# Banded layers ordered by a timetable with eight places per tile, masks apart from scores

**Trace summary.** One profiled execution on the slowest core, in us unless ns is written; L12 is line 12 of the kernel. 1 busy time (PEld: TensorE's weight loads), 2 busy tenths in 40 slices (PEclk: granted clock), 3 DMA queues, 4 the chain that ended last, 5 costly groups with the idle time before them and its releaser, 6 DMA issues.

```text
span 366.6 us, 6038 instructions; the slowest of 8 cores (362.9 to 366.6 us)
## 1 busy us (share of the span) xinstructions
PE 303.2 (83%) x2231; PEld 168.6 (46%) x2231; DVE 232.1 (63%) x627; ACT 177.6 (48%) x357; POOL 93.3 (25%) x98
## 2 busy tenths in 40 slices
PE   0898889999999999999999978575878967776882
PEld 0674445534444444444433434344756634455642
DVE  3832753386898888898800578868334985765333
ACT  1633042114088778877875034665263661766210
POOL 1712257080000000000000117536220566263000
PEclk9999999999999999999999999899689996997867
DMA  7994000001320000000000011100000111000000
GB/s 200 309 323 162 0 1 3 1 0 34 105 79 0 3 0 2 2 0 3 2 0 2 1 25 34 29 2 16 2 0 2 29 29 31 14 2 2 1 14 15
DMA packets 7085, 13.53 MB, mean 37 GB/s; under 512 B 1952, under 2 KB 3104, under 8 KB 6928
## 3 DMA queue, kind: packets, MB, share of 16 engines
q1 hardware_dynamic: 6624, 12.58, 12.1%
q10 hardware_dynamic: 432, 0.57, 0.5%
HBM read 9.08 MB, written 0.26 MB: 25 GB/s over the span
## 4 chain that ended last, share of the span: by engine, by line
PE 56%; DVE 14%; ACT 10%; issue 10%; DVEq 4%; POOL 2%; POOLq 2%; DMA 1%; ACTq 0%
PE ps L1412 9%; PE ps L1374 7%; PE ps L1235 7%; PE ps L1400 4%; ACT l_p L765 4%; PE ps L1504 3%; PE ps L1599 3%; PE ps L1573 3%; PE ps L1319 3%; PE ps L1545 2%; PE ps L1533 2%; PE ps L1332 2%; POOLq L479 2%; PE ps L1421 1%; ACT arena L663 1%
## 5 line engine op out<-in xcount | busy, mean ns | idle before, releaser
L1000 DVE TENSOR_REDUCE mx<-ps 128x1 fp32r<-128x512 f32 x128 | 80.7, 686 | 12.0 <-PE ps L1374 11.7
L663 ACT ACTIVATE arena<-ps 128x512 f32<-128x512 f32 x128 | 69.7, 598 | 18.8 <-PE ps L1400 17.0
L1235 PE MATMUL ps<-calm 128*128 128x512 bf16 x223 | 61.0, 392 | 0.7 <-DVE ln_ve L830 0.7
L516 POOL TENSOR_TENSOR ln_rs<-ln_ve,small 128x2 f32<-128x2 f32 (+1 forms) x10 | 8.3, 825 | 182.8 <-DVE ln_ve L830 136.3
L1412 PE MATMUL ps<-arena,v_aug 128*32 128x256 f32 x512 | 40.3, 390 | 3.2 <-ACT oT L694 3.2
L765 ACT ACTIVATE l_p<-ps,l_nb,l_sc 128x128 f32<-128x128 f32 x64 | 23.4, 468 | 25.3 <-DVE l_nb L1135 25.2
L1235 PEld LDWEIGHTS ps<-calm 128*128 128x128 bf16 x223 | 19.9, 102 | 30.0 <-issue 12.8
L1374 PE MATMUL ps<-kk,q_max 32*128 32x512 f32 x128 | 33.2, 494 | 0.0
L548 POOL TENSOR_TENSOR rn<-ssq,small 128x8 f32<-128x8 f32 x16 | 26.0, 1641 | 20.8 <-DVE ssq L1090 20.8
L1504 PE MATMUL ps<-wqkv_sb,hT 128*128 128x512 f32 x48 | 27.0, 648 | 3.2 <-ACT hT L705 1.8
L1400 PE MATMUL ps<-q_exp,kk 32*128 32x512 f32 x128 | 27.3, 407 | 0.0
(11 more groups left out here) (240 smaller groups left out, 507.6 us busy)
## 6 DMA issues: line engine op xcount, KB each, us to landing
arena<-x SPq DMA_DIRECT2D x4, 448.0 KB, 9.5
arena<-arena SPq DMA_DIRECT2D x14, 128.0 KB, 2.3
wqkv_sb<-wqkv SPq DMA_DIRECT2D x1, 1536.0 KB, 16.2
kk<-near SPq DMA_DIRECT2D x14, 64.0 KB, 2.1
fw_sb<-fw SPq DMA_DIRECT2D x1, 682.0 KB, 15.4
wa_sb<-ew_a SPq DMA_DIRECT2D x1, 640.0 KB, 10.0
wd_sb<-ew_d SPq DMA_DIRECT2D x1, 640.0 KB, 12.0
arena<-c_rot SPq DMA_DIRECT2D x1, 512.0 KB, 11.4
```

Source lines behind the costliest of these rows:

```text
L663: act.activation(prob[:, w % 3, 2 * jp + i, :], ps[:, exp_bank(m), :], ACT.Exp, scale=HD ** -0.5).then_inc(s_exp, 1)
L1000: dve.tensor_reduce(mx[:, s % 2, qt, c:c + 1], ps[:, 3 + n % 3, :], AX.X, ALU.max, negate=True).then_inc(s_amax, 1)
L1235: pe.matmul(ps[:, bank, :], calm[:, 0:P], calm[:, :], start=True, stop=True)
```

**Old kernel.**

| | before |
|---|---|
| median of 3 runs, us | 369.24 (367.92 to 369.90) |
| the profiled execution's own time, us | 368.12 |
| span of its slowest core, us | 366.6 (cores 362.9 to 366.6) |
| busy: TensorE, VectorE, ScalarE, GpSimd | 303.2, 232.1, 177.6, 93.3 us |
| shares of the chain that ended last | PE 56%, DVE 14%, ACT 10%, issue 10% |
| mean granted clock, cores 0 to 7 | 0.96 six times, 0.957, 0.947 |

**Task.**

```python
def _layer(x, wqkv, qs, ksc, wo, lg, lb, w1, b1, w2, b2):
    h = shift_token(x)                       # upper 64 columns come from the row before
    q, k, v = split(h @ wqkv)                # 8 heads of 64
    q, k = l2norm(q) * qs, l2norm(k) * ksc
    q, k = rotary_xpos(q, k)
    o = local_attention(q, k, v)             # window 64: own block and the one before, masked, softmax
    x = x + o @ wo
    h = layernorm(shift_token(x)) * lg + lb
    a, g = split(h @ w1 + b1)                # 341 hidden columns each
    return x + (a * gelu(g)) @ w2 + b2
...
for l in range(2): x = _layer(x, ...)
x = x_before + _layernorm(x)
```

**Modification.** A tile now has eight places, and every operation of a tile has an offset of its own in the tables AT (per tile) and HALF_AT (per half of the feed-forward part); a layer begins 67 places after the one before. The order in which an engine's loop names the operations of one place also changes. Masks are issued apart from scores; the squares of q and of k are apart; the bias of the feed-forward part is added apart from the down product; the last norm is in three parts. The output product always uses bank 7, where it was bank 1 for tiles 0 and 1. Matmuls that only keep TensorE occupied ("stir") are fewer in the fill of the first layer, and one is added ahead of each first transpose of probabilities.

```diff
-        TILE = 4
-        PROJECT = -2 * TILE
-        TURN = PROJECT + 5
-        PROBS = 2
-        WEIGH = TILE
-        OUTPUT = TILE + 2
-        HALF_START = (2 * TILE + 3, 4 * TILE + 3)
-        HALF_FF = (HALF_START[0] + 2, HALF_START[1] + 2)
-        LEAD, LATE = 1 - PROJECT, -3
-        LAST = HALF_FF[1] + 6
-        LAYER_SLOTS = 28
+        TILE = 8
+        AT = dict(project_k=-19, project_q=-16, project_v=-12, turn_k=-8, turn_q=-8, mask=-7, scores=-6, probs0=2,
+                  probs1=4, weigh=7, output=8,
+                  squares_k=-14, squares_q=-13, values=-2, copy_k=-5, copy_q=-4, exps0=-1, exps1=1, copy_probs0=6,
+                  copy_probs1=6, heads=9,
+                  rotate_k=-17, sums=-15, rotate_q=-14, scale_k=-13, max0=-6, max1=-2, sum0=-1, sum1=1, added=7,
+                  norm_k=-15, rows_q=-14, norm_q=-12, norm0=-3, norm1=-2)
+        HALF_AT = dict(turn_rows=(-20, -4), shift=(16, 43), turn_normed=(25, 51), up0=(26, 54), up1=(30, 56),
+                       up2=(32, 57), down0=(36, 59), down1=(44, 63), down2=(45, 63),
+                       copy_rows=(-21, 1), copy_normed=(27, 49), gelu0=(30, 57), gelu1=(39, 60), gelu2=(43, 62),
+                       moments=(18, 36), normed=(20, 44), hid0=(26, 53), hid1=(28, 54), hid2=(35, 56),
+                       bias=(34, 51), rows=(37, 62), last_moments=(52, 63), last_normed=(52, 66), last_added=(57, 79),
+                       rstd=(18, 38), last_rstd=(61, 79))
+        LAYER_SLOTS = 67
+        FIRST, LAST = -21, 80
...
-            def local_scores(l, t):
+            def local_masks(l, t):
 
 
                 if l or t:
                     pe.wait_ge(l_exp, 2 * (l * T + t))
+                if l and not t:
+                    pe.wait_ge(f_hid, chunk_no(l - 1, 1, 2) + 1)
                 masked = band[:, 0 if t else 1, :].unsqueeze(1).to_broadcast([P, PAIRS, P])
                 for e in range(2):
                     pe.matmul(ps[:, 3 + e, :].rearrange("p (a c) -> p a c", a=PAIRS), ident_bf[:, :], masked,
                               start=True, stop=False, skip_group_check=True)
+
+            def local_scores(l, t):
+
                 pe.wait_ge(l_qT, l * T + t + 1)
                 pe.wait_ge(l_kT, l * T + t + 1)
...
-                pe.wait_ge(l_pn, half_no(l, t, e))
                 if t + 1 < T:
                     pe.wait_ge((l_kT, l_qT)[e], l * T + t + 2)
+                if e == 0:
+                    stir(5, 1)
+                pe.wait_ge(l_pn, half_no(l, t, e))
...
                 if t >= 1:
-                    pe.wait_ge(l_o if wo_bank(t - 1) != 7 else l_res, l * T + t)
+                    pe.wait_ge(l_res, l * T + t)
...
                 pe.wait_ge(l_o, l * T + t + 1)
-                if t == 0:
-                    pe.wait_ge(l_kread, l * T + T)
-                elif wo_bank(t) == wo_bank(t - 1):
-                    pe.wait_ge(l_res, l * T + t)
                 for a in range(PAIRS):
-                    last = pe.matmul(ps[:, wo_bank(t), 0:D], l_oT[:, a, :], wo_sb[:, l, a, :],
+                    last = pe.matmul(ps[:, 7, 0:D], l_oT[:, a, :], wo_sb[:, l, a, :],
                                      start=(a == 0), stop=(a == PAIRS - 1))
...
-                if l == 0 and n < 0:
-                    stir(4, 2)
+                t = tile_at(n, "project_k")
+                if t is not None:
+                    pe.wait_ge(s_cols, turn_no(l, 0, t // 2))
+                    project(l, t, 1)
+                    if l == 0 and n < AT["mask"]:
+                        stir(4, 4)
+                t = tile_at(n, "turn_k")
+                if t is not None:
+                    turn_q_or_k(l, t, 1)
+                t = tile_at(n, "weigh")
+                if t is not None:
+                    local_weigh(l, t)
+                t = tile_at(n, "mask")
+                if t is not None:
+                    local_masks(l, t)
+                t = tile_at(n, "output")
+                if t is not None:
+                    output_rows(l, t)
+                t = tile_at(n, "scores")
+                if t is not None:
+                    local_scores(l, t)
...
```

More of the change, by code:

```diff
@@ L380, in timetable, with tile_at, half_at, half_norm_no @@
         def timetable():
[L382 to L395, removed]
+            return [(l, s - l * LAYER_SLOTS) for s in range(FIRST, (LAYERS - 1) * LAYER_SLOTS + LAST)
+                    for l in range(LAYERS) if FIRST <= s - l * LAYER_SLOTS < LAST]
+        def tile_at(n, op):
+            t, r = divmod(n - AT[op], TILE)
             return t if r == 0 and 0 <= t < T else None
+        def half_at(n, op):
+            return HALF_AT[op].index(n) if n in HALF_AT[op] else None
         def half_no(l, t, e):
             return 2 * (l * T + t) + e + 1
-        def wo_bank(t):
-            return 1 if t < 2 else 7
+        def half_norm_no(l, h):
+            return 5 + 2 * l + h
+        def last_norm_no(h):
+            return 5 + 2 * LAYERS + h
         def turn_no(l, what, h):
@@ L567, in _ @@
             for l, n in timetable():
[L568 to L572, removed]
+                t = tile_at(n, "norm_k")
                 if t is not None:
                     inverse_norms(l, t, 1)
-                t = tile_in(n, PROJECT + 3)
+                t = tile_at(n, "rows_q")
+                if t is not None:
+                    q_rows(l, t)
+                t = tile_at(n, "norm_q")
                 if t is not None:
                     inverse_norms(l, t, 0)
-                t = tile_in(n, PROJECT + 4)
+                t = tile_at(n, "norm0")
                 if t is not None:
[L580 to L584, removed]
+                    norm_probs(l, t, 0)
+                t = tile_at(n, "norm1")
+                if t is not None:
+                    norm_probs(l, t, 1)
+                h = half_at(n, "rstd")
+                if h is not None:
+                    rstd(half_norm_no(l, h), 2)
+                h = half_at(n, "last_rstd")
+                if h is not None and l == LAYERS - 1:
+                    rstd(last_norm_no(h), 2)
         @block.scalar
@@ L721, in gelu, with squares @@
                                bias=fb1_sb[0:m, l, 1, c:c + 1]).then_inc(f_act, 1)
-            def squares(l, t):
+            def squares(l, t, c):
                 i = l * T + t + 1
@@ L727, in squares @@
                     act.wait_ge(l_ss, i - 1)
-                for j, c in enumerate((1, 0)):
-                    act.wait_ge(l_qkv, 3 * (i - 1) + j + 1)
-                    act.activation(sq[:, c, :], ps[:, c, :], ACT.Square).then_inc(l_sq, 1)
+                act.wait_ge(l_qkv, 3 * (i - 1) + (2, 1)[c])
+                act.activation(sq[:, c, :], ps[:, c, :], ACT.Square).then_inc(l_sq, 1)
             def values(l, t):
@@ L772, in heads_out @@
                 act.copy(l_oT[:, :, :].rearrange("p a n -> p (a n)"), ps[:, 7, :]).then_inc(l_o, 1)
+            columns_late(0, 0)
+            columns_late(0, 1)
             for l, n in timetable():
-                t = tile_in(n, TURN + 1)
+                t = tile_at(n, "values")
+                if t is not None:
+                    values(l, t)
+                t = tile_at(n, "squares_q")
+                if t is not None:
+                    squares(l, t, 0)
+                h = half_at(n, "copy_rows")
+                if h is not None and l >= 1:
+                    columns_late(l, h)
+                t = tile_at(n, "copy_probs0")
+                if t is not None:
+                    turned_probs(l, t, 0)
+                t = tile_at(n, "heads")
+                if t is not None:
+                    heads_out(l, t)
+                t = tile_at(n, "exps1")
+                if t is not None:
+                    exps(l, t, 1)
+                    if t == T - 1:
+                        act.activation(scratch[:, :], zero, ACT.Gelu)
+                t = tile_at(n, "squares_k")
+                if t is not None:
+                    squares(l, t, 1)
+                t = tile_at(n, "copy_k")
+                if t is not None:
+                    turned_k(l, t)
+                t = tile_at(n, "copy_q")
@@ L777, in _ @@
                 if t is not None:
                     turned_q(l, t)
[L779 to L789, removed]
+                t = tile_at(n, "exps0")
@@ L790, in _ @@
                 if t is not None:
                     exps(l, t, 0)
[L792 to L797, removed]
-                if t is not None:
[L799 to L815, removed]
+                t = tile_at(n, "copy_probs1")
+                if t is not None:
+                    turned_probs(l, t, 1)
+                h = half_at(n, "copy_normed")
+                if h is not None:
+                    normed_columns(l, h)
+                for c in range(len(FF)):
+                    h = half_at(n, f"gelu{c}")
+                    if h is not None:
+                        gelu(l, h, c)
+                        if c == len(FF) - 1 and h == 1 and l + 1 < LAYERS:
```

(160 more changed lines are left out.)

**Predicted.** The prediction took the hand-over between engines in the banded layers as the bound: 2.8 + 1.2 + 2.2 + 0.7 - 1.5 = 5.4, plus about 1 us for interleaving; 369.2 less 6.4 is 362.8 us, between 357 and 368.5.

**Effect.** New time over old: 0.9487, so faster.

The changed kernel took 350.31 us (median of 4 runs, 349.38 to 351.0) against 368.58 us (367.62 to 369.9) for the kernel before on the same chip: ratio 0.9487, 95% interval 0.945 to 0.9523, or 18.3 us less. The forecast was 362.8 us, with a range of 357 to 368.5.

The account below looks back on a forecast made before the run.

Parts of the forecast that it names:

- The work is latency bound, and the order counts, not the amount.: Two banded layers, last 150 us or so: no engine is full; hand-over between engines, tile after tile, ends the stage.
- The granted clock: Banded layers: named only as a risk, thinner filling lowering the clock, already 0.75 in the last 35 us; no gain counted.
- Masks out of the chain: Banded layers: mask matmuls put ahead of transposed probabilities run while q and k are copied; 2.5 to 3 of 3.5 us.
- Less filling in the fill of the first layer: First layer's fill, 221 to 226 us: fewer idle-time matmuls in the chain, 0.43 us a pair; saves 1 to 1.5 us.
- Second parts of the feed-forward down product behind the shift: Feed-forward part: moving second parts of the down product behind the shift may give another 0.5 to 1 us.
- The last addition ahead of the first half's norm: Last layer, tile 3: the output rows' addition now precedes the first half's norm on VectorE; saves 2.2 us.
- About 1 us for better interleaving elsewhere: Elsewhere in the kernel: a lump gain of about 1 us, added to the 5.4 us sum of the named terms.
- Charges of 1.5 us: Per tile: extra idle-time matmul, about 0.3 us eight times where no wait fits it, and weighing waiting on a shared bank.
- The strongest case for a slower kernel, 373 us: Eight tiles: a late operation holds an in-order engine 1 us each, thinner filling lowers the clock; about 373 us, slower 0.12.

**Why the prediction was right on the side and wrong on the size.**

The forecast of 362.8 us was on the right side, and a third of the size: 6.4 us against 18.3, and the measured 350.3 us lie below the whole range of 357 to 368.5. The main cause of the measured outcome has two parts of about equal size. First, the new order seldom leaves TensorE in the long waits behind which its clock halves (one such stretch on core 0 where there were seven): filling those waits in the kernel before with matmuls that only keep TensorE occupied, its order unchanged, took it from 369.1 to 359.4 us, 9.7 us. Second, at about equal clock, the new order is shorter by the remaining 9.1 us. Setting the two halves of a tile's maxima and exponentials apart, so that ScalarE copies the heads between them, accounts for 5.4: with the halves together and the clock held up the changed kernel took 355.7 us instead of 350.3. That this amount and the other parts simply add up is assumed.

- *The work is latency bound, and the order counts, not the amount.* Right. VectorE's and ScalarE's busy times didn't change (232.1 to 232.0 and 177.6 to 177.9 us), and the banded part on the slowest core went from 155.1 to 134.9 us.
- *The granted clock.* This is the step that failed most: a term of 9.7 us was put at nothing. The clock stood in the rows that the prediction quoted, 0.86 and 0.75, and it was read as a risk of slowing only, "while the thinner filling lowers the granted clock". That a reordering which shortens TensorE's waits gives the clock back had no term in the sum. It rose to 0.984 to 0.994 over the whole span. It is worth 9.7 us for the slowest core and 6.7 us for core 0, whose span went from 364.0 to 357.3 us with the waits filled. What it would be worth if all slowed time counted: core 0's five stretches of the banded part (15.8, 34.1, 33.2, 34.0 and 34.0 us, at clocks 1.00, 0.90, 0.90, 0.90 and 0.87) lack 14.5 us of full clock. The Trainium skill, TensorE: Matmul & The Clock Gate, section Terms, prices the loss as throttled time times (1 - K/N). Here that is an estimate of 29 us (the time at half clock that such a lack stands for) times one half, 14.5 us. The run gave 6.7, and the measurement decides; that the rest was off the path or idle time is argued and not measured, and the filling matmuls may have cost something themselves.
- *Masks out of the chain, 2.5 to 3 us.* Wrong. The pieces did leave the chain, but with the masks put back right ahead of the scores the changed kernel took 350.5 us against 350.3, with 1.71 us of mask matmuls in its chain again. The sum of a line's pieces in the chain is what the line occupies, not what its removal gives. That the next wait (for the copied k and q, or the probabilities) takes its place is argued; no trace was followed for it. Two of the six mask pieces lasted 0.85 us because of the half clock, and so belonged to the clock's account (the granted clock was 0.50 in both).
- *Less filling in the fill of the first layer, 1 to 1.5 us.* In size: the fill went from 15.8 to 14.4 us. No run took this piece alone.
- *Second parts of the feed-forward down product behind the shift, 0.5 to 1 us.* Not measured; no run took it alone.
- *The last addition ahead of the first half's norm, 2.2 us.* The interval between the last output product and its addition shortened by 3.37 - 1.09 = 2.3 us, as said. Not all of it arrived: from that product's start to the end is 20.9 us before and 20.0 after on core 7, where the twelve products behind the last layer norm fell partly into a half-clock stretch and took 4.54 us; before, they were busy for 1.99 and 1.09 us.
- *"About 1 us for better interleaving elsewhere".* This is the second step that failed: the halves set apart alone gave 5.4 us. On core 0 VectorE waited 13.7 us in all for output products ahead of their additions, and now waits 2.0. In the kernel before, ScalarE runs eight exponentials (2.9 us), for some tiles two squares behind them, and only then the heads copy; the output product follows, and VectorE, in order, stands at the addition with the sums and rotations of the next tiles behind it.
- *Charges of 1.5 us for the extra matmul per tile and for the bank that output product and weighted sums now share.* The matmuls cost nothing that shows: without them the changed kernel took 351.0 us. The shared bank wasn't tested alone.
- *The strongest case for a slower kernel, 373 us.* ScalarE's second exponentials behind the heads copy were feared as a block. This placement, taken together with the maxima on VectorE, is the most valuable that a run isolates, 5.4 us. The other half of that case, that less filling lowers the clock, did not happen: the clock rose.

Of the 9.1 us at about equal clock, 3.7 are not isolated, and their cause stays open. The traces of core 0 place them: the fill is 1.4 us shorter, and with the clock held up in both, the first layer's first to fourth maximum took 33.4 us in the old order and 28.8 in the new one with its halves together. Which operation's place does that is not shown.

**What to carry to other kernels.**

Look at the granted clock in slices before summing a chain: where it falls behind a wait of TensorE, the wait costs twice, once as a wait and once in the slow work behind it. Some filling matmuls in just that wait give back the clock (here 69 at ten points were worth 9.7 us with no other change); a reordering that removes the wait can give back both. Place an engine's short operations that others wait for (a copy, an addition) between the halves of its long ones, and look in the view of waits for the in-order engine that stands at such an operation with other work behind it. Don't take the sum of a line's pieces in the chain as the gain from moving it, unless the wait that ends last without it has been looked up.

**What the runs showed of the hardware.**

The clock has a part in how far the cores of one chip drift apart. With the long waits in place, the spans of the eight cores differed by 3.7 us in the profiled execution (362.9 to 366.6) and by 2.2 to 5.5 us in seven others of the same kernel; with these waits filled by added matmuls they differed by 1.1 to 1.6 us in all four executions (356.8 to 357.9 in the profiled one). Whether a given wait is followed by half clock differs from core to core: with the changed kernel core 5 showed no such stretch before its work ended, core 0 one at about 236 us, core 3 one at about 273 us. The metric takes the slowest core, so it gains more from the filled waits (9.7 us) than the mean core's span does (364.4 to 357.3, 7.1 us).

One more matmul of 0.21 us ahead of each first transpose of probabilities changed nothing (369.6 us, clock still 0.947 to 0.962); four to eleven in each of the chosen waits did (359.4 us, 0.988 to 0.997).
